# Attention with the value product two steps behind the scores instead of one, the output copy and the turn one step later

### Which function is being tuned?

```python
def _L0_attn_ref(x, W_kqv, m):
    kqv = x @ W_kqv                       # (2, 2048, 768)
    k, q, v = split into 16 heads of 16
    rel = arange(S)[None, :] - arange(S)[:, None]
    score = einsum('bqhd,bkhd->bhqk', q, k) / sqrt(256) + m * rel
    score = where(causal, score, -inf)
    attn = softmax(score)
    return einsum('bhqk,bkhd->bqhd', attn, v)
x = x + layernorm(attn(layernorm(x)))
x = x + layernorm(ffn(layernorm(x)))      # three large layers, fp32
```

### What does the change do?

The value product of step k-1 that stood at the end of step k becomes that of step k-2, so the last two steps' products follow the last step. ScalarE copies `ps_o` after the second step of the next block instead of the first. The turn moves from two steps after the block's end to three. Nothing else of the schedule is edited; the wait of the load still names the same count of value products.

```diff
-LAST_TURN = 2
+LAST_TURN = 3
+VALUE_LAG = 2
@@ attention_schedule
-        values = [("values", k - 1, None)] if k else []
+        values = [("values", k - VALUE_LAG, None)] if k >= VALUE_LAG else []
@@
-    return out + [("values", total - 1, None), ("turn", GROUPS - 1, QB - 1)]
+    return out + [("values", k, None) for k in range(total - VALUE_LAG, total)] + [("turn", GROUPS - 1, QB - 1)]
@@ stage_attention, scalar
-                if j == 0 and k:
+                if j == VALUE_LAG - 1 and k >= VALUE_LAG:
                     copy_out(n - (i == 0), (i - 1) % QB)
```

### Where does the old version spend its time?

The page is one execution under the profiler, slowest core; times in us unless marked ns, Lnnn a source line. Parts: engine busy times, 40 slices in busy tenths (PEclk is TensorE's granted clock), DMA queues, the critical chain, the costliest instruction groups (busy, mean ns, idle before and its releaser), DMA issues. The chain is left out here.

```text
span 1795.4 us, 28855 instructions
## 1 busy us (share of the span) xinstructions
PE 1629.9 (91%) x10912; PEld 1062.3 (59%) x10912; DVE 1108.6 (62%) x2200; ACT 886.4 (49%) x1160; POOL 372.0 (21%) x234
## 2 busy tenths in 40 slices
PE   6543999999999999999999986999999989999997
PEld 5443544544445444454444534788888867888886
DVE  6331987978879789797987945444444425433353
ACT  2221065666766566666666676344444434333432
POOL 2000567576575770000000000000000000000000
PEclk9776599999999899999999989999999989999999
DMA  6556530502305032050310004111111224231111
GB/s 178 165 170 197 121 69 26 114 25 58 81 26 114 25 66 49 3 90 2 68 24 2 1 25 140 71 70 70 70 70 70 107 82 141 83 127 70 70 70 36
DMA packets 64300, 136.73 MB, mean 76 GB/s; under 512 B 5867, under 2 KB 41963, under 8 KB 57451
## 3 DMA queue, kind: packets, MB, share of 16 engines
q1 hardware_dynamic: 59876, 119.60, 23.8%
q0 software_dynamic: 4320, 15.73, 3.0%
HBM read 85.63 MB, written 48.50 MB: 75 GB/s over the span
## 5 line engine op out<-in xcount | busy, mean ns | idle before, releaser
L632 DVE TENSOR_REDUCE att_part_max<-att_ring 128x1 f32<-128x512 f32 (+3 forms) x1280 | 697.9, 604 | 124.2 <-PE att_ring L701 117.0
L605 ACT ACTIVATE att_probs<-att_ps_s 128x1024 f32<-128x1024 f32 (+3 forms) x640 | 546.4, 896 | 374.8 <-PE att_ps_s L668 188.9
L697 PE MATMUL att_ring<-ks,qs 56*128 56x512 f32 (+3 forms) x640 | 239.2, 485 | 29.5 <-DVE att_vg L617 27.3
L697 PE MATMUL att_ring<-att_ks,att_qs 56*128 56x512 f32 (+3 forms) x640 | 226.5, 457 | 1.4 <-DVE att_part_max L632 0.8
L835 PE MATMUL fout_ps<-fout_ah,fout_h2h 128*128 128x512 f32 x512 | 201.1, 393 | 9.1 <-DVE fout_al L1183 8.8
L697 PEld LDWEIGHTS att_ring<-ks,qs 56*128 56x128 f32 x640 | 106.0, 200 | 167.7 <-DVE att_part_max L632 120.2
L835 PE MATMUL fin_ps<-fin_hh,fin_h1h 128*128 128x512 f32 x512 | 201.6, 394 | 3.6 <-DVE fin_hl L1013 3.6
L835 PE MATMUL fout_ps<-fout_al,fout_h2h 128*128 128x512 f32 x512 | 200.5, 392 | 0.0
L835 PE MATMUL fin_ps<-fin_hl,fin_h1h 128*128 128x512 f32 x512 | 200.4, 391 | 0.0
L697 PEld LDWEIGHTS att_ring<-att_ks,att_qs 56*128 56x128 f32 x640 | 96.2, 188 | 148.1 <-DVE att_part_max L632 128.1
L668 PE MATMUL att_ps_s<-att_qs,att_ks 58*128 58x512 f32 (+3 forms) x640 | 167.0, 426 | 16.6 <-DMA att_qs<-att_cut_lo 15.2
(11 more groups left out here) (132 smaller groups left out, 2360.3 us busy)
## 6 DMA issues: line engine op xcount, KB each, us to landing
h<-fin_ho SPq DMA_DIRECT2D x16, 1024.0 KB, 3.9
att<-h SPq DMA_DIRECT2D x8, 2048.0 KB, 8.7
qs<-qst SPq DMA_DIRECT2D x16, 320.0 KB
att_qs<-qst SPq DMA_DIRECT2D x16, 320.0 KB
vs<-qkv_vt SPq DMA_DIRECT2D x8, 544.0 KB
kst<-qkv_kqh SPq DMA_DIRECT2D x16, 256.0 KB
kst<-qkv_kql SPq DMA_DIRECT2D x16, 256.0 KB
qst<-qkv_kql SPq DMA_DIRECT2D x16, 256.0 KB
```

Source lines behind the costliest of these rows:

```text
L605: nc.scalar.activation(probs[k % P_SLOTS][:, 2 * p:2 * p + 2, skip:TB], ps_s[p][:, :, skip:TB], ACT.Exp).then_inc(exp_done, 1)
L632: nc.vector.reduce_max(part_max[:, h, t, c:c + 1], bank[:, 0:max_width(t, c)], axis=AX.X).then_inc(ring_used, 1)
L697: last = nc.tensor.matmul(bank[:, 0:w], qs[n % 2][p][rows, t * P:(t + 1) * P], ks[n % 2][p][rows, c * TB:c * TB + w], start=True, stop=not ...
```

### How long did it take before?

| what | value |
|---|---|
| time, median of 3 runs | 1806.17 us |
| lowest and highest run | 1801.65, 1808.84 us |
| the profiled execution's own time | 1797.09 us |
| its span | 1795.4 us |
| mean granted TensorE clock | 0.941 of full speed |
| TensorE (PE) busy | 1629.9 us, 91% |
| VectorE (DVE) busy | 1108.6 us, 62% |
| ScalarE (ACT) busy | 886.4 us, 49% |
| GpSimd (POOL) busy | 372.0 us, 21% |
| busy in 300 to 450 us: PE, DVE, ACT | 145.91, 128.49, 97.22 of 150 us |

### What did the forecast say?

The prediction took TensorE, in a loop with VectorE over three banks, to bound the attention. Step-12 waits of 10.8 us in four groups and 3 us in two, summed as about +13 us, gave 1818 us, range 1807 to 1826.

### What happened to the run time?

New time over old: 1.0152, so slower.

| | before | changed |
|---|---|---|
| median of the runs of this comparison | 1807.51 us (4 runs) | 1833.98 us (4 runs) |
| lowest and highest | 1801.65, 1809.65 us | 1828.7, 1839.17 us |
| the profiled execution's own time, its span | 1797.09, 1795.4 us | 1835.08, 1833.4 us |
| mean granted TensorE clock of that execution | 0.941 | 0.920 |

The changed kernel takes 1.0152 times as long, 95% interval 1.0113 to 1.019: 26.5 us by the medians. The profiled execution of before ran 10 us under its median, so the two traces lie further apart (38.0 us) than the medians do.

A forecast was written before the change was run, and what follows sets the result against it.

The forecast's parts named there:

- The longer lag takes no wait away.: Attention loop: scores ahead of the value product already wait for the same exponentials, so the lag of two saves nothing.
- The load starts one step later, and its end with it.: Load of group n+1, waiting for the last product of group n-1: starts and ends 2.84 us later.
- The scores of step 12 pay for it: Step 12, cut queued behind the load: four groups pay about 2.7 us each (10.8), two 1.5 us each (3).
- The sum is about +13 us.: Whole kernel: the waits of six groups added up, with the extra value product after the last step mostly hidden.
- The work of a step stays.: Attention steps: the change leaves the work of each step as it was; only the release of buffers moves.
- The strongest way to the other side: Steps 6 and 26, eight groups: separating turn and cut saves about half a microsecond each, stall absorbed; about 1798 us.

### Why the prediction had the direction and half of the size

The prediction said 1818 us, 1807 to 1826; the changed kernel took 1833.98 us, 26.5 us more than before instead of 12. (Its terms add up to 13.8 us, which it wrote as about 13 and used as 12; that is the smaller part of the miss.)

The main cause of the outcome is the later release of the buffers. The attention goes through eight groups of heads of 40 steps each. The load of the next group waits for the last value product of an earlier group, and the lag of two put that product a step later. On the same DMA queue, behind the load, stand eight small transfers, the "cut", for which the scores of step 12 wait; in both traces their packets moved only as the load ended (issued from 566 us on, moved at 577 to 578 us before; 582 and 597 to 598 us in the changed kernel). So a later load makes TensorE wait there. With that one product put back at its old step, and the lag, the copy and the turn left as changed, the kernel took 1803.5 us, the same as before (ratio 0.999, 0.9964 to 1.0016). With nothing but that release made one product later in the kernel before, it took 1828.0 us, 21.5 us more (the load then starts 2.9 us later, where the change moved it by 2.25 us). The loss has two parts: TensorE waits at step 12, and it runs at half its clock behind its stalls for longer than before.

Point by point:

- *The longer lag takes no wait away.* Right. The exponentials were ready before the product was reached, and with the release kept the lag of two gained nothing.
- *The load starts one step later, and its end with it.* Right: it started 3.34 us into its group instead of 1.09, so 2.25 us later, where 2.84 us was taken from a step in the middle of a block; the step at a group's start is shorter.
- *The scores of step 12 pay for it: four groups 2.7 us each, two with some slack 1.5 us each, 13.8 us.* Right, and nearly to size in sum: the waits grew from 2.8 to 14.4 us, by 11.6 us; 2.74, 2.34 and 2.76 us in three of the four, 1.62 and 1.26 us in the two. The fourth was not like the others: it grew by 0.88 us. During the loads of the first three another 1.1 to 1.6 MB ran on GpSimd's queue, in the last three groups none; that GpSimd's traffic is what sets them apart was not tested.
- *"The sum is about +13 us."* This is the step that failed. The sum has the stalls in it and nothing for TensorE's clock after them, although the trace of before had the price to be read: both kernels have an older stall at step 24, and behind each of those of 2.9 us the granted clock of the next 15 us was 0.77 to 0.89; steps 23 to 28 took 20.5 to 20.9 us in the groups with 6.8 us at 1.2 GHz and 19.3 or 19.4 us in those with 3.4 us. In the profile of the changed kernel the time at 1.2 GHz within the attention rose from 63.7 to 129.8 us, 17.1 us of it behind the stalls at step 12 and 44.4 us behind those at step 24.
- *The work of a step stays.* Nearly: steps 16 to 22 and 29 to 39 took 4.8 us longer in sum, at the full clock, and about as much longer with the release kept, where the total did not suffer.
- *The strongest way to the other side: taking turn and cut apart gains half a microsecond sixteen times.* That gain did not show. With the turn alone moved the kernel took 1807.7 us (ratio 1.0018, 0.999 to 1.0046).

What the clock costs can be read within one profile. In the kernel with the release kept (that one product back at its old step), two neighbouring groups wait 2.48 and 2.52 us at step 24 and then run the same work; steps 23 to 28 take 22.9 us with 13.7 us at the low clock in one and 18.8 us with 3.4 us in the other. That is 4.1 us for 10.3 us, 0.40 us per microsecond at 1.2 GHz. In the changed kernel with the maxima and cuts computed 20 steps ahead instead of 18, group 6 takes 20.6 us in steps 10 to 15 with a wait of 2.17 us and 10.2 us of low clock, and a group without either takes 15.2: 3.2 us for 10.2, or 0.31. As an estimate, the 66 us more of low clock are then worth 20 to 26 us, and the waits grew by 9.3 us over both steps together (those at step 24 became 0.4 us shorter in most groups); the sum of 30 to 36 us holds the 32.3 us by which the attention grew in the two profiles. The Trainium skill, TensorE: Matmul & The Clock Gate, Terms, puts the penalty at about the throttled time times one minus the clock's ratio, which is an estimate of 0.5 us per microsecond here. The figures above are 0.31 to 0.40, and they decide.

How long the low clock lasts is not set by the order of work and the wait alone: with the release kept the same work behind the same wait had 3.4 us of it in one group and 13.7 us in the next, TensorE busy throughout. The same page of the Trainium skill, Part 1, What's actually happening, says that the counting of the monitor behind TensorE's clock runs on its own and does not start with the kernel. Equal groups that fare differently would agree with that; no run here shows the counting itself. Single runs of one kernel differ in the same way: of ten with the release kept the quickest took 1792.9 us at a mean granted clock of 0.943, and the next to slowest 1811.7 us at 0.929.

What stays open is why the first seven groups of the changed kernel had so much low clock behind step 24: 13.7 us at a stretch in five of them. With the release kept and the same order of work it was two of seven. With the products one step behind, as before, it was none: over the kernel before, the one with the later release and the one with the turn moved, no group of 21 had more than 6.8 us. So the order of work may be what makes the long stretches possible, with the late release making them more frequent; that rests on one profile of each kernel and is not shown. That the long ones belong to the stall at step 24 is shown, since they vanish with it; how much of the 26.5 us they cost is not, as a loss of nearly this size comes about without them: with that stall taken out of both kernels the change still cost 24.7 us (1790.7 against 1766.0 us), nearly all of it at steps 10 to 15 in the profiles, where the low-clock time then was 64.9 us against 6.8. With the products of the last block, steps 23 to 39, back at one step behind, in order to tell whether their width behind the stall matters, the kernel took 1828.9 us; but that edit made a wait of its own (1.61 us for the output copy) and left the question undecided.

### What carries over to other kernels?

When work is moved to a later place, look at every wait on its completion, those of the DMA queues above all: the value product started 1.6 us after its exponentials were ready and looked free to move, but it was also the release of a 4 MB load, and that load had no slack in four of six groups. The Trainium skill, DMA: Bandwidth & Descriptors, Two DMAs through the same engine are not ordered, says that within one queue of an engine descriptors start in order; so a small transfer that is needed soon is better not issued behind a large one. The trace agrees: in the kernel before, the cut of step 12 was issued from 566 to 571 us and its packets moved at 577 to 578 us, as the load ended; the scores that waited for it began at 579.70. No run here put the cut on another queue. Price a stall of TensorE at its length and the low clock behind it, read from a stall that the trace already has: here 11.6 us of added waiting at step 12 (in the profiles) went with 26.5 us of time (in the medians). And take the stall that is there first: computing maxima and cuts two steps earlier removed a wait of 2.9 us per group and the low clock behind it, and took 2.3% off the kernel before (1766.0 us, ratio 0.9768, 0.9736 to 0.98).

### What did the runs show of the hardware?

- Short waits can be enough to lower TensorE's clock: behind 1.92 and 2.17 us without work the next 15 us ran at a granted clock of 0.66 and 0.67, and with the waits of 2.9 us at step 24 removed the low clock there went from 51.2 us to none. The length of the wait doesn't decide alone: behind 1.26, 1.37 and 1.62 us in the changed kernel there was no low clock, behind 1.63 us at the same step in the kernel with the later release there were 10.2 us of it, and behind 1.14 us in the kernel before 6.8 us.
- The clock can stay at 1.2 GHz for 13.7 us with TensorE shown busy for 15.00 of 15.00 us (granted clock 0.55 in that stretch); behind an equal wait, with the same work, it was 3.4 us (0.89).
- At that clock this part of the kernel lost 0.31 to 0.40 us per microsecond, where half of TensorE's speed for the whole of it would be 0.5. VectorE's busy time hardly changed between the two kernels (1108.6 and 1110.1 us), so the other engines' share of the time would explain the difference; that reason is argued and not tested.
